# Two small TensorE products exchange their places in the turn of the first attention

**Profile.** One profiled execution on the slowest core, in us unless ns is written; L12 is line 12 of the kernel. 1 busy time (PEld: TensorE's weight loads), 2 busy tenths in 40 slices (PEclk: granted clock), 3 DMA queues, 4 the chain that ended last, 5 costly groups with the idle time before them and its releaser, 6 DMA issues.

```text
span 707.9 us, 22954 instructions
## 1 busy us (share of the span) xinstructions
PE 611.2 (86%) x8205; PEld 461.0 (65%) x8205; DVE 477.4 (67%) x1287; ACT 378.9 (54%) x900; POOL 337.8 (48%) x593
## 2 busy tenths in 40 slices
PE   2888399999988999998899999999769999999960
PEld 1565266666655545544666666776459899999960
DVE  2777677877835677667667888888756755555536
ACT  3888167666663334442467666676625444444420
POOL 3666322222322255433233476667637886555540
PEclk9999689999999999999799999999969999999985
DMA  7468827565582045775442334401122222222119
GB/s 189 138 195 199 209 53 154 134 160 143 187 167 77 11 161 192 243 271 227 196 92 75 93 83 111 114 25 34 38 56 66 73 76 70 68 64 68 54 42 345
DMA packets 65407, 87.66 MB, mean 124 GB/s; under 512 B 11528, under 2 KB 52752, under 8 KB 65296
## 3 DMA queue, kind: packets, MB, share of 16 engines
q1 hardware_dynamic: 55736, 74.84, 37.4%
q0 software_dynamic: 4352, 8.99, 4.0%
q10 hardware_dynamic: 5208, 2.36, 1.2%
HBM read 43.99 MB, written 41.96 MB: 121 GB/s over the span
## 4 chain that ended last, share of the span: by engine, by line
PE 57%; DVE 20%; issue 6%; ACT 2%; DMA 2%; DVEq 0%; SPq 0%; POOL 0%; POOLq 0%; ACTq 0%
PE bank L1825 12%; PE bank L817 7%; DVE nm L1070 6%; PE bank L1833 6%; PE bank L1679 5%; PE bank L769 4%; PE bank L798 4%; PE bank L801 3%; PE bank L829 3%; PE bank L841 2%; PE bank L752 2%; DMA kk<-results 1%; DVE e0ch L1648 1%; PE bank L837 1%; PE bank L1474 1%
## 5 line engine op out<-in xcount | busy, mean ns | idle before, releaser
L939 ACT ACTIVATE pr<-bank 128x512 f32<-128x512 f32 x256 | 147.2, 602 | 87.6 <-PE bank L801 87.3
L1070 DVE TENSOR_REDUCE nm<-bank 128x8 f32<-128x1024 f32 x128 | 155.7, 1221 | 42.3 <-PE bank L769 41.8
L1825 PE MATMUL bank<-exxt,qq 128*128 128x128 f32 (+1 forms) x864 | 110.5, 279 | 1.4 <-ACT exxt L1866 0.7
L1825 PEld LDWEIGHTS bank<-exxt,qq 128*128 128x128 f32 (+1 forms) x864 | 102.0, 186 | 2.4 <-ACT exxt L1866 1.1
L1798 POOL DMA_INDIRECT results<-exy,exre x72 | 71.8, 998 | 25.4 <-issue 25.3
L817 PE MATMUL bank<-pr,wide_values 128*18 128x128 f32 x2048 | 82.6, 280 | 0.0
L1679 PE MATMUL bank<-e0ch,expert_w 128*128 128x512 f32 x128 | 70.0, 629 | 7.5 <-DVE e0ch L1648 7.5
L798 PE MATMUL bank<-qq,kk 48*128 48x128 bf16 x1024 | 75.7, 221 | 0.1
L801 PE MATMUL bank<-mt,pick 64*128 64x128 bf16 x1024 | 75.5, 221 | 0.0
L1904 DVE TENSOR_TENSOR exhi<-bank,exsi 128x384 f32<-128x384 f32 x72 | 40.1, 558 | 50.2 <-PE bank L1825 38.2
L1355 POOL DMA_INDIRECT sorted_in<-rrrow,rrpli x64 | 63.0, 984 | 16.5 <-issue 15.6
(11 more groups left out here) (246 smaller groups left out, 1100.5 us busy)
## 6 DMA issues: line engine op xcount, KB each, us to landing
sorted_in<-values SPq DMA_DIRECT2D x25, 715.0 KB, 5.9
kk<-k_parts SPq DMA_DIRECT2D x64, 96.0 KB
qq<-q_parts SPq DMA_DIRECT2D x64, 96.0 KB
exx<-sorted_in SPq DMA_DIRECT2D x72, 65.0 KB
kk<-k_parts SPq DMA_DIRECT2D x64, 64.0 KB
qq<-q_parts SPq DMA_DIRECT2D x64, 64.0 KB
k_parts<-pj_parts SPq DMA_DIRECT2D x8, 384.0 KB, 3.4
q_parts<-pj_parts SPq DMA_DIRECT2D x8, 384.0 KB, 3.6
```

Source lines behind the costliest of these rows:

```text
L939: act.activation(probs[c], st_bank[(n * NC + c) % ST][:], ACT.Exp, scale=scale).then_inc(exp_s, 1)
L1070: dve.tensor_reduce(neg_max[n % 2][:, u * 2 * C4:(u + 1) * 2 * C4], score_banks(n, u).rearrange("q (h k) -> q h k", k=T), AX_X, ALU.max, n ...
L1825: mm = pe.matmul(to[q.p][0:fn, f * T:(f + 1) * T], own_w[q.p][:, w0 + f0:w0 + f0 + fn], x, start=True, stop=True)
```

**Starting point.**

| | us |
|---|---|
| median of three runs | 710.25 (708.5 to 711.89) |
| the profiled execution, its own time | 709.63 |
| its span | 707.9 |
| TensorE matmul busy | 611.2 (86%) |
| VectorE busy | 477.4 (67%) |
| ScalarE busy | 378.9 (54%) |
| GpSimd busy | 337.8 (48%) |
| granted TensorE clock, mean | 0.951 |

**Computes.**

```python
qp = q @ w_q.T + b_q            # q = layernorm(x);  kp, vp from ctx_1024
...
score = jnp.einsum('bhqd,bhkd->bhqk', qh, kh) * scale    # 16 heads of 8
attn = jax.nn.softmax(score, axis=-1)
out = jnp.einsum('bhqk,bhkd->bhqd', attn, vh)
out = out.transpose(0, 2, 1, 3).reshape(B, T, D)
return out @ w_o.T + b_o
...
x = x + _L0_xattn_ref(_layernorm(x, axis=-1), ctx_1024, ctx_1024, ...)
x = x + _L0_ffn_ref(...)    # top 1 of 8;  then a causal attention, top 2 of 8
```

**Modification.** In the first attention the output product (`project_out`) and its addition (`add`) are made for sequence n-3 instead of n-2. The product stands where the normalised output was turned, ahead of the mixture's second half; the normalised output of n-2 (`turn_normalised`) is turned behind the second half of the transposed scores, directly ahead of `turn_output`. ScalarE's copy of it moves between the third and fourth exponential, and VectorE's addition between the two maxima.

```diff
@@ TensorE
                     if seq(n + 1):
                         turn_maxima(n + 1)
-                    if not causal and seq(n - 2):
-                        turn_normalised(n - 2)
+                    if not causal and seq(n - 3):
+                        project_out(n - 3)
...
                         scores(n + AHEAD, 1)
...
-                    if not causal and seq(n - 2):
-                        project_out(n - 2)
                     if seq(n):
                         scores_t(n, 1)
+                    if not causal and seq(n - 2):
+                        turn_normalised(n - 2)
                     if seq(n - 1):
                         turn_output(n - 1)
@@ ScalarE
                         keep_maxima(n + 1)
-                    if not causal and seq(n - 2):
-                        keep_normalised(n - 2)
...
                         exponential(n, 2)
+                    if not causal and seq(n - 2):
+                        keep_normalised(n - 2)
+                    if seq(n):
                         exponential(n, 3)
@@ VectorE
+                    if not causal and seq(n - 3) and (n - 3) % G == 0:
+                        dve.wait_ge(biased, (n - 3) // G + 1)
+                    if not causal and seq(n - 3):
+                        add(n - 3)
                     if seq(n + AHEAD):
                         reduce_pair(n + AHEAD, 1)
-                    if not causal and seq(n - 2) and (n - 2) % G == 0:
-                        dve.wait_ge(biased, (n - 2) // G + 1)
-                    if not causal and seq(n - 2):
-                        add(n - 2)
```

**After the run.** Faster: a run takes 1.1% less time than it did.

The changed kernel takes 702.93 us (four runs, 702.1 to 704.42) against 710.05 us (708.5 to 711.89) before it in the same comparison: ratio 0.9894, 95% interval 0.987 to 0.9918, 7.1 us faster.

What follows compares the result with a forecast made beforehand. TensorE and VectorE handing score banks to and fro set a 4.0 us turn; 0.19 us saved over some 30 turns gives 5.7 us, less 0.9 and 0.3, net 4.5: 705.7 us, between 702.0 and 709.5.

Steps and rivals of the forecast that it cites:

- both sources of the gain: First attention, each turn: a true wait of TensorE filled, 0.09 us, and the output product's gap beside fp32 products, 0.1 us.
- The filled wait: TensorE's second score product, waiting for the first maximum: the longer output product entering that half-turn gives 0.09 us a turn.
- The lonely product: Output product alone between bf16 products: beside other fp32 products a gap within its 0.42 us goes, estimated 0.1 us.
- VectorE and ScalarE have room: First attention: VectorE's addition between the two maxima, where it waits for scores, should delay nothing; ScalarE has room too.
- strongest way to the slower side: Longer first half-turn delays the second maximum 0.12 us, turned output waits for ScalarE's copy: 713 us; chance of slower 0.05.
- What is given back: Last group's keys land late, TensorE stands 1.27 us; five faster turns ahead make that some 0.9 us longer.
- The extra turn: End of the first attention: the last sequence's product takes one more turn, estimated at 0.3 us.

**Why the prediction was right, and where it was too small.**

The forecast was 705.7 us in a range of 702.0 to 709.5, with "faster by over 0.5%" the likeliest; 702.93 us came, 7.1 us faster where 4.5 had been forecast, near the lower end of the range. The direction and both sources of the gain were right, the larger one at less than half its size, and one price fitted by luck.

**The main cause.** In the old order the output product, which uses all 128 rows of TensorE's array, stood alone between score products that use 48. There it cost 0.57 us a turn; next to other 128-row work it costs 0.31 us. Moving the product by that one place, within its half-turn and with nothing else changed, cut the turn (one sequence) from 3.97 to 3.71 us, where the whole change reaches 3.63, and the kernel to 702.66 us. That this equals the 702.93 us of the whole change is in part chance: the traced run escaped stops near the end of the attention, told below, that the changed kernel has. Putting the turned normalised output alone into the product's old place in the changed kernel gave back 0.25 us a turn; it took 706.97 us, 4.0 us more than the change (3.5 us by the ratios to before of the two comparisons). That the neighbours decide is shown by these two kernels; that it is their number of rows is what is left once the format is excluded, and no run changed the rows alone. Where the Trainium skill bears on it, TensorEngine Tiling (Array Packing), section Key Properties, says that changing the tiling mode, not only the tile, drains TensorE. The traces agree in kind, though none names a mode: the 0.33 us from score load to product is the same for an fp32 and for a bf16 product, where the next transposed-score load follows the score load in 0.19 us. The page gives no price.

**The filled wait: right.** In each turn TensorE's second score product stood behind a gap of 0.30 us, waiting for VectorE's first maximum. The prediction took 0.09 us of it as a true wait, because the same step shows 0.21 us elsewhere without a wait, and had the longer piece that moves into this half-turn fill it. After the change the gap is 0.21 us. With the product next to other 128-row work but the wait left, the turn was 3.71 us against 3.63 us: 0.08 us. With the halves as in the change but one piece alone, it was 3.88 us against 3.97 us before: 0.09 us.

**The lonely product: the term that was too small.** The prediction estimated 0.1 us a turn for the product's new neighbours; 0.26 us was measured. It read only the 0.42 us from the product's start to the next load, of which 0.11 us went (0.31 us are left), and missed the 0.14 us ahead of it: the product started 0.33 us behind the second score load, where work of the same kind follows in 0.19. It also named fp32 against bf16 as the reason; the bf16 product in the old place paid the same gap. The two terms should have summed to 0.34 us a turn, not 0.19: 7.5 us over 22 turns.

**VectorE and ScalarE have room: right in the steady turns, wrong once.** The prediction had VectorE's addition, moved between the two maxima, delay nothing. The first half-turn grew from 1.72 to 1.79 us and pushed the second maximum back by less than the 0.12 us of the prediction's strongest way to the slower side; the turned output did not wait for ScalarE's copy in the steady turns, so nothing of the second half was lost. But where VectorE makes the next stage's statistics ahead of the addition, the next turned normalised output waited 0.53 us for it (at 178.15 us), which the kernel before does not show.

**What is given back: the size right by luck, the reason wrong.** The prediction had TensorE's 1.27 us stop near the end as late keys, growing by 0.9 us because faster turns reach them sooner. The stops came to 1.70 and 0.45 us, that is 0.88 us more. But the one before the change stands behind the first of eight score products, and the keys are waited for ahead of that one:

```profile
197.12 0.23 PE L769 MATMUL bank<-kk,qq 48*128 48x128 bf16 x1
198.62 0.39 PE L769 MATMUL bank<-kk,qq 48*128 48x128 bf16 x7 [1.27 <-issue]
```

With the last stage's expert weights loaded later, the changed kernel's trace has no such stop, and the attention from its first turned output to its last output product is 2.6 us shorter. The size fitted by luck: with the weights' load in place the stops come to none in the trace of the kernel with only the product moved, to 0.56 us with the product in bf16 in its old place, and to 0.71 and 1.59 us with the turned normalised output alone.

At the steady rate the last nine turns would have gained 9 x 0.34 = 3.1 us; they gained 0.65. Of the 2.4 us that are missing, the growth of the stops accounts for 0.88 and the late addition for 0.53. The other 1.0 us is not split up here: the next stage's statistics and ScalarE's scaling are mixed into these turns, and the final ones hold no score products.

**The extra turn: nearly right.** The last sequence's product takes one more turn. From the last turned output to the last output product 2.29 us pass instead of 1.80, 0.49 us more where 0.3 was estimated.

**What to carry to other kernels.**

Try TensorE's work grouped by how many rows of the array it uses, and read the price of a lonely instruction from the load before it to the load behind it, against the same stretch without it; the instruction's own stretch hid half of it here (0.14 of 0.26 us). A gap named after a wait is slack only beyond what the same step shows where nothing is waited for. A stop inside a run of products that share their operands is hardly the fault of the operands: look at what the DMA engines carry at that time.

**What the runs showed that was not expected.**

- Alone between products on 48 rows, a 128-row fp32 product costs 0.57 us, an fp32 turn of 128x128 0.40 us, a bf16 product 0.30 us; next to other 128-row work the first two cost 0.31 and 0.14 us. The difference is 0.26 us for both of these.
- While weights came in at 365 GB/s, TensorE stopped for 1.70 and 0.45 us, and in the trace with the weights later not at all. Runtime: NRT & Kernel Launch of the Trainium skill, section Instruction fetch mechanics, says that each sequencer fetches its instructions over a DMA queue of its own and that the cost of crossing a block is mostly hidden. The profile's page agrees with the first in that it has a queue marked as instruction (68 packets, 1.11 MB). On the second, the stops would be a place where the cost is not hidden, if late instructions are what they are; no run shows that. The kernel with only the product moved had the same load at the same time, and its trace has no such stop.
- Loading those weights one stage later is worth some 3 to 4 us on top of the change (699.82 us, two runs, against 702.93; ratios to before 0.9839 and 0.9894).
